# A scan kernel on one core: delta x of half the half-steps transposed on TensorE, and a quarter of their decay multiply on VectorE

### What does this kernel compute?

```python
def _ssm_layer(x, A_log, Dp, W_dbc, W_dt, b_dt):
    A = -jnp.exp(A_log)
    dbc = jnp.einsum('ble,ce->blc', x, W_dbc)
    delta, Bm, Cm = jnp.split(dbc, [DT_RANK, DT_RANK + N_STATE], axis=-1)
    delta = jax.nn.softplus(jnp.einsum('blr,er->ble', delta, W_dt) + b_dt)
    dA = jnp.exp(delta[..., None] * A)
    dBx = (delta * x)[..., None] * Bm[:, :, None, :]
    ...
    y = jnp.einsum('blen,bln->ble', hs, Cm)
    return y + Dp * x
```

### What does the change do?

Delta x of the half-steps with f = 0 is no longer split into limbs beside delta: VectorE writes it to `zt`, TensorE transposes it into `psS`, and ScalarE and VectorE split it there into `u3`, whose rows are (sequence, step) and whose columns are the 64 channels. `um` becomes two tiles: `ua`, the moving operand of the products, has the 64 channels next to each other; `ub`, the stationary operand, keeps its layout. First rounding goes from step 8 to step 9 with the transpose in step 8, the last limb from slot 6 to slot 5. At f = 0 GpSimd multiplies three of the four blocks of the state, and VectorE the fourth (`decay_quarter`), right after its add of the time step before. Weights are loaded per layer into a smaller tile.

```diff
-CZ_STEP, ZA_STEP, ZL_STEP, P0_STEP, P1_STEP = 1, 3, 4, 8, 12
+CZ_STEP, ZA_STEP, ZL_STEP, DT_STEP, P0_STEP, P1_STEP = 1, 3, 4, 8, 9, 12
...
-DL_SLOT, R1_SLOT, P2_SLOT = 2, 4, 6
+DL_SLOT, R1_SLOT, P2_SLOT = 2, 4, 5
...
-        um = [sb(f"um{k}", [128, 6, HALF, T * 4], BF16) for k in range(2)]
+        ua = [sb(f"ua{k}", [128, 4, T * 4, HALF], BF16) for k in range(2)]
+        ub = [sb(f"ub{k}", [128, 2, HALF, T * 4], BF16) for k in range(2)]
...
-        d3 = sb("d3", [128, 5, 3, T * 16], BF16)
+        d3 = sb("d3", [128, 4, 3, T * 16], BF16)
+
+        u3 = sb("u3", [T * 16, 2, 3, HALF], BF16)
...
-        zone, done, bone = slice(0, COLS), slice(COLS, 2 * COLS), slice(2 * COLS, 3 * COLS)
-        both, limbed, b_one = slice(0, 2 * COLS), slice(0, 5 * COLS // 2), slice(5 * COLS // 2, 3 * COLS)
-        ub = nc.dram_tensor("ub", [2, 2, 3, 4, 128, T * 4], BF16, kind="Internal").ap()
+        zone, dx_one, b_all = slice(0, COLS), slice(COLS, 3 * COLS // 2), slice(3 * COLS // 2, 5 * COLS // 2)
+        both, limbed, b_one, turned_dx = slice(0, 2 * COLS), slice(0, 2 * COLS), slice(2 * COLS, 5 * COLS // 2), slice(2 * COLS, 2 * COLS + 128)
+        at0, at1 = slice(0, T * 16), slice(T * 16, COLS)
+        ubd = nc.dram_tensor("ubd", [2, 3, 4, 128, T * 4], BF16, kind="Internal").ap()
+        uad = nc.dram_tensor("uad", [2, 2, 3, 4, T * 4, HALF], BF16, kind="Internal").ap()
...
-                for v in range(2):
-                    sp.dma_start(ub[k, v].rearrange("l x n g -> n (l x) g"), d3[:, 2 + 2 * v].rearrange("p l (x g) -> p (l x) g", x=4)).then_inc(S["s_us"], 16)
-                sp.dma_start(ux[k].rearrange("l n x -> n l x"), d3[:, 3]).then_inc(S["s_ux"], 16)
+                sp.dma_start(ubd[k].rearrange("l x n g -> n (l x) g"), d3[:, 3].rearrange("p l (x g) -> p (l x) g", x=4)).then_inc(S["s_us"], 16)
+                sp.dma_start(ux[k].rearrange("l n x -> n l x"), d3[:, 2]).then_inc(S["s_ux"], 16)
                 sp.wait_ge(S["s_ud"], there)
                 for j in range(3):
                     src = ud[k, j].rearrange("(g e) x -> g (e x)", e=16).unsqueeze(0).broadcast_to([3, 8, 16 * COLS])
                     sp.dma_start(row[k][24 * j:24 * j + 24, :, :], src).then_inc(s_row[k], 16)
+                sp.wait_ge(S["s_q2"], c + 1)
+                sp.dma_start(uad[k].rearrange("b l x g e -> (x g) (b l) e"), u3[:].rearrange("r b l e -> r (b l) e")).then_inc(S["s_ua"], 16)
...
             def limbs_in(c, c0):
 
-                k, there, free, loaded = c0 % 2, snap(sp, c * 32 + 32), snap(sp, c * SLOTS - SLOTS), snap(sp, c * 16 + 16)
+                k, free, there = c0 % 2, snap(sp, c * SLOTS - SLOTS), snap(sp, c * 16 + 16)
+                wait(sp, S["s_dxb"], free, (c0 - 1) * SLOTS)
                 sp.wait_ge(S["s_us"], there)
-                wait(sp, S["s_dxb"], free, (c0 - 1) * SLOTS)
                 for b in range(2):
-                    src = ub[k, 1].rearrange("l x (b n) g -> b (l x) (n g)", b=2)[b].unsqueeze(0).broadcast_to([3, 12, HALF * T * 4])
-                    sp.dma_start(um[k][b:72:2, 4 + b, :, :], src).then_inc(s_um[k], 16)
+                    src = ubd[k].rearrange("l x (b n) g -> b (l x) (n g)", b=2)[b].unsqueeze(0).broadcast_to([3, 12, HALF * T * 4])
+                    sp.dma_start(ub[k][b:72:2, b, :, :], src).then_inc(s_um[k], 16)
+                sp.wait_ge(S["s_ua"], there)
                 for x in range(4):
                     for b in range(2):
-                        src = ub[k, 0, :, x].rearrange("l (b n) g -> b l (n g)", b=2)[b].unsqueeze(1).broadcast_to([3, 3, HALF * T * 4])
-                        sp.dma_start(um[k][2 * x + b:72:8, x, :, :], src).then_inc(s_um[k], 16)
-                sp.wait_ge(S["s_ux"], loaded)
+                        src = uad[k, b, :, x].rearrange("l g e -> l (g e)").unsqueeze(1).broadcast_to([3, 3, HALF * T * 4])
+                        sp.dma_start(ua[k][2 * x + b:72:8, x, :, :], src).then_inc(s_um[k], 16)
+                sp.wait_ge(S["s_ux"], there)
                 sp.dma_start(rdx[k][0:24, :, :], ux[k].rearrange("l (r e) x -> (l r) (e x)", e=16)).then_inc(s_rdx[k], 16)
...
+                    mine = 3 if f == 0 else 4
+                    now = half_step(hb[k], t, f)[:, 0:mine].rearrange("p x a e -> p x (a e)")
                     before = half_step(hb[(k + 2) % 3], T - 1, f) if t == 0 else half_step(hb[k], t - 1, f)
-                    before = before.rearrange("p x a e -> p x (a e)")
+                    before = before[:, 0:mine].rearrange("p x a e -> p x (a e)")
...
+            def turned(j):
+                return u3[:, :, j, :]
+
+            def turned_values():
+                return psS[0:T * 16, turned_dx].rearrange("r (b e) -> r b e", b=2)
+
             def values():
-                return psS[:, limbed].rearrange("p (q x) -> p q x", q=5)
+                return psS[:, limbed].rearrange("p (q x) -> p q x", q=4)
+
+            def decay_quarter(p, p0, k, t):
+                now = hb[k][:, 3, t, :, :]
+                before = hb[(k + 2) % 3][:, 3, T - 1, :, :] if t == 0 else hb[k][:, 3, t - 1, :, :]
+                if t == 0:
+                    dve.wait_ge(S["s_exp"], p * STEPS + STEPS)
+                if t == 0 and p0 in FIRST:
+                    nc.vector.memset(now, 0.0).then_inc(S["s_v"], 1)
+                else:
+                    wait(dve, S["s_h"], p * SLOTS + (2 * t - 1), p0 * SLOTS + 2 * t - 1)
+                    nc.vector.tensor_tensor(now, now, before, ALU.mult).then_inc(S["s_v"], 1)
 
             def period(p, k, ls, p0):
                 c, c0, l2 = p + 2, p0 + 2, ls[3]
                 kx = c0 % 3
+                if ls[1] is not None:
+                    decay_quarter(p, p0, k, 0)
...
                         dve.wait_ge(S["s_u"], n)
+                        if f == 0:
+                            dve.wait_ge(S["s_v"], p * T + (t + 1))
                         nc.vector.tensor_tensor(now, now, new, ALU.add).then_inc(S["s_h"], 1)
+                        if f == 0 and t + 1 < T:
+                            decay_quarter(p, p0, k, t + 1)
...
-                        nc.vector.tensor_tensor(psS[:, done], psS[:, zone], xin[kx][:], ALU.mult).then_inc(S["s_dd"], 1)
+                        nc.vector.tensor_tensor(zt[:, at0], psS[:, at0], xin[kx][:, at0], ALU.mult).then_inc(S["s_dd"], 1)
+                        nc.vector.tensor_tensor(psS[:, dx_one], psS[:, at1], xin[kx][:, at1], ALU.mult).then_inc(S["s_dd"], 1)
                     if s == R1_SLOT:
                         dve.wait_ge(S["s_p0"], c + 1)
+                        dve.wait_ge(S["s_q0"], c + 1)
                         nc.vector.tensor_tensor(values(), values(), limb(0), ALU.subtract).then_inc(S["s_r1"], 1)
+                        nc.vector.tensor_tensor(turned_values(), turned_values(), turned(0), ALU.subtract).then_inc(S["s_r1"], 1)
                     if s == P2_SLOT:
                         dve.wait_ge(S["s_p1"], c + 1)
+                        dve.wait_ge(S["s_q1"], c + 1)
                         nc.vector.tensor_tensor(limb(2), values(), limb(1), ALU.subtract).then_inc(S["s_p2"], 1)
+                        nc.vector.tensor_tensor(turned(2), turned_values(), turned(1), ALU.subtract).then_inc(S["s_q2"], 1)
...
                     if i == P0_STEP and l2 is not None:
 
-                        act.wait_ge(S["s_dd"], c + 1)
+                        act.wait_ge(S["s_dt"], c + 1)
                         if c0 > 0:
                             act.wait_ge(s_row[(c0 - 1) % 2], halves(c - 1, c0 - 1) * ROWS)
-                            act.wait_ge(S["s_us"], c * 32)
+                            act.wait_ge(S["s_us"], c * 16)
                             act.wait_ge(S["s_ud"], c * 32)
                             act.wait_ge(S["s_ux"], c * 16)
+                            act.wait_ge(S["s_ua"], c * 16)
                         nc.scalar.activation(d3[:, :, 0, :], limbs, ACT.Copy).then_inc(S["s_p0"], 1)
+                        nc.scalar.activation(u3[:, :, 0, :], dx_limbs, ACT.Copy).then_inc(S["s_q0"], 1)
                     if i == P1_STEP and l2 is not None:
-                        act.wait_ge(S["s_r1"], c + 1)
+                        act.wait_ge(S["s_r1"], c * 2 + 2)
                         nc.scalar.activation(d3[:, :, 1, :], limbs, ACT.Copy).then_inc(S["s_p1"], 1)
+                        nc.scalar.activation(u3[:, :, 1, :], dx_limbs, ACT.Copy).then_inc(S["s_q1"], 1)
...
-                        last = nc.tensor.matmul(out, um[k][:, 4:6, :, g].rearrange("p b n -> p (b n)"), um[k][:, 0:4, :, g], start=True, stop=True)
+                        last = nc.tensor.matmul(out, ub[k][:, :, :, g].rearrange("p b n -> p (b n)"), ua[k][:, :, g, :], start=True, stop=True)
...
+                    if i == DT_STEP and l2 is not None:
+                        pe.wait_ge(S["s_dd"], c * 2 + 2)
+                        nc.tensor.transpose(psS[0:T * 16, turned_dx], zt[:, at0], ident[:]).then_inc(S["s_dt"], 1)
```

(69 more changed lines are left out.)

### What did one profiled run look like?

One profiled execution on the slowest core, in us unless ns is written; L12 is line 12 of the kernel. 1 busy time (PEld: TensorE's weight loads), 2 busy tenths in 40 slices (PEclk: granted clock), 3 DMA queues, 4 the chain that ended last, 5 costly groups with the idle time before them and its releaser, 6 DMA issues. The chain is left out here.

```text
span 9535.3 us, 165389 instructions
## 1 busy us (share of the span) xinstructions
PE 8195.1 (86%) x49258; PEld 3895.6 (41%) x49258; DVE 5881.3 (62%) x6688; ACT 4772.8 (50%) x10731; POOL 6195.5 (65%) x2676
## 2 busy tenths in 40 slices
PE   6888888888888888888888888888888888878979
PEld 3343433344334334433334444334343344335655
DVE  4666666666666666666666666666666666654348
ACT  4555555555555555555555555555555555533332
POOL 5777777777777777777777777777777777750000
PEclk8878788777887878778888888888888878875559
DMA  3222222222222222222232222222323222220000
GB/s 75 41 41 41 40 42 40 41 40 40 42 40 42 40 41 41 40 41 40 42 59 51 51 51 52 51 51 52 52 51 58 50 50 50 52 52 6 0 0 14
DMA packets 1650303, 405.56 MB, mean 43 GB/s; under 512 B 1497713, under 2 KB 1585364, under 8 KB 1648741
## 3 DMA queue, kind: packets, MB, share of 16 engines
q1 hardware_dynamic: 1649509, 395.03, 22.9%
HBM read 273.29 MB, written 121.48 MB: 41 GB/s over the span
## 5 line engine op out<-in xcount | busy, mean ns | idle before, releaser
L327 POOL TENSOR_TENSOR h<-h 128x1024 f32<-128x1024 f32 x2624 | 6142.0, 2362 | 2298.3 <-DVE h L377 1813.7
L479 ACT ACTIVATE h<-psD 128x480 f32<-128x480 f32 (+1 forms) x6312 | 3484.1, 592 | 3625.9 <-PE psD L566 3549.2
L377 DVE TENSOR_TENSOR h<-h,psX 128x1024 f32<-128x1024 f32 x2630 | 3211.5, 1221 | 1702.4 <-PE psX L509 1123.6
L566 PE MATMUL psD<-row,al 128*128 128x160 bf16 x16832 | 2237.4, 262 | 1047.3 <-ACT h L479 602.8
L509 PE MATMUL psX<-um 128*128 128x256 bf16 x5260 | 2654.4, 639 | 9.0 <-DVE h L377 9.0
L566 PEld LDWEIGHTS psD<-row,al 128*128 128x128 bf16 x16832 | 1505.8, 111 | 2287.8 <-issue 1122.8
L373 DVE TENSOR_TENSOR psX<-psX,bt 128x1024 f32<-128x1024 f32 x1315 | 1617.7, 1230 | 868.2 <-PE psX L512 868.0
L578 PE MATMUL psC<-h,cz 128*32 128x320 f32 x16832 | 1857.7, 519 | 4.5 <-DVE h L377 2.8
L509 PEld LDWEIGHTS psX<-um 128*128 128x128 bf16 x5260 | 665.2, 151 | 1478.2 <-issue 1318.2
L512 PE MATMUL psX<-rdx,sel 128*128 128x256 bf16 x5260 | 994.3, 319 | 87.0 <-issue 71.3
L512 PEld LDWEIGHTS psX<-rdx,sel 128*128 128x128 bf16 x5260 | 476.6, 108 | 1020.0 <-issue 733.0
(11 more groups left out here) (127 smaller groups left out, 4116.7 us busy)
## 6 DMA issues: line engine op xcount, KB each, us to landing
row<-ud SPq DMA_DIRECT2D x789, 120.0 KB
um<-ub SPq DMA_DIRECT2D x526, 90.0 KB
um<-ub SPq DMA_DIRECT2D x2104, 22.5 KB
ud<-d SPq DMA_DIRECT2D x526, 60.0 KB, 1.9
ub<-d SPq DMA_DIRECT2D x526, 60.0 KB, 6.4
y<-ysb SPq DMA_DIRECT2D x1315, 16.0 KB, 2.5
yld<-y SPq DMA_DIRECT2D x450, 40.0 KB
ux<-d SPq DMA_DIRECT2D x263, 60.0 KB, 6.2
```

The lines of the kernel that those rows point to most:

```text
L327: nc.gpsimd.tensor_tensor(now, now, before, ALU.mult).then_inc(S["s_u"], 1)
L377: nc.vector.tensor_tensor(now, now, new, ALU.add).then_inc(S["s_h"], 1)
L479: nc.scalar.activation(hb[ke][:, :, :, :, e0:e0 + ne].rearrange("p a t x e -> p (a t x) e"), psD[i % 2][:, 0:ne * COLS].rearrange("p (e c) ...
L566: last = nc.tensor.matmul(psD[i % 2][:, v * COLS:(v + 1) * COLS], al[:, 16 * q + j + v, :], row[k][:, j + v, :], start=True, stop=True)
```

### What were the times without the change?

| what | value |
| --- | --- |
| time, median of 3 runs (range) | 9544.76 us (9533.81 to 9551.6) |
| profiled execution: its own time, its span | 9537.29 us, 9535.3 us |
| TensorE matmul busy | 8195.1 us (86%) |
| GpSimd busy | 6195.5 us (65%) |
| VectorE busy | 5881.3 us (62%) |
| ScalarE busy | 4772.8 us (50%) |
| DMA, mean rate over the span | 43 GB/s |
| granted TensorE clock of the profiled execution | 0.802 |

### What was expected?

TensorE's program order and delta's DRAM loop were taken to bound the kernel together. Gains of 3.9, 1.2 and 1.5 us less 1.9 make 4.7 us a chunk, 27.6 instead of 32.3: 8310 us, range 7950 to 8750.

### Did it help?

Faster: a run takes 12.4% less time than it did.

| | before | after |
| --- | --- | --- |
| time, median of 8 runs each (range) | 9543.06 us (9522.82 to 9562.43) | 8361.93 us (8342.94 to 8369.23) |
| ratio, 95% interval | 1 | 0.8762 [0.8751, 0.8773] |
| TensorE matmul busy | 8195.1 us (86%) | 6238.6 us (75%) |
| VectorE busy | 5881.3 us (62%) | 7248.0 us (87%) |
| GpSimd busy | 6195.5 us (65%) | 5734.1 us (69%) |

The saving of 1181 us over 263 chunks is 4.5 us a chunk. First the groups of instructions by line and form of the kernel after, 4000 to 4320 us (columns as in the earlier trace rows).

A forecast was written before the change was run, and what follows sets the result against it.

The forecast's parts named there:

- The speed of the products: TensorE, recurrence stage: the four products reading adjacent elements take about 0.7 us instead of 2.02, 6.5 us less a chunk.
- The stationary operand, still strided: Strongest way to the other side: `ub` keeps the products at 2 us, giving 9890 us; slower had chance 0.05.
- How much of it counts: About three of five product groups lie between the wait for `row` and the last limb: 3.9 us a chunk.
- The earlier last limb: Taking delta's last limb a slot earlier, in the loop through DRAM, gives about 1.2 us a chunk.
- The way through DRAM: One of two small-packet stores ahead of the `row` loads goes: about 1.5 us a chunk.
- The work added against it: Transpose, rounding one step later and second set of limb operations cost about 1.9 us a chunk.
- The quarter: VectorE gains five quarters of a 1.22 us operation, about 1.5 us a chunk, yet stays under 27.6 us.

### Why the time was predicted rightly, and what was priced wrongly on the way

The prediction was 8310 us in a range of 7950 to 8750; measured were 8361.93 us. The sum came out because errors in its terms nearly cancelled, and that much of it was luck: the gain without VectorE's part of the decay multiply was forecast too small by about 1 us a chunk, and that part cost 1.3 us where it was taken to cost nothing.

**The main cause.** The kernel is faster because four products at a time take 0.66 us instead of 2.02 us, and because delta's limbs get through DRAM to the next chunk sooner; the part of the multiply moved to VectorE took time back. The kernel before stood against two limits that lay close together: TensorE's program order, with slow products in it, and the loop in which delta's limbs go through DRAM to the next chunk. The change moved both. Reading adjacent elements alone, in the kernel before, gave 600 of the 1181 us. Going back to the strided read in the kernel after cost about 760 us, and taking delta's last limb (the store of which starts the trip through DRAM) one slot later there cost about 790 us. These do not add up to the gain, since each remedy alone leaves the other limit: with the packed read alone TensorE waited 5.3 us a chunk for `row`, with the strided read put back it hardly waited for `row` (9.4 us in 3500) and was busy with products.

**The speed of the products: right.** Four products were put at 0.7 us instead of 2.02 us; they take 0.66 us. The four products from `rdx`, as many columns read in runs of four elements, which took 0.63 us in the kernel before, were a fair guide. The stationary operand, still strided, was named as what might hold the products at 2 us; it did not. The Trainium skill, page "SBUF — State Buffer", section "Door 1: The DMA port swizzle", says that SBUF has lines of 16 bytes and that each access to a new line costs extra. The trace agrees: with 40 bytes from one bf16 element to the next a product of 256 columns took 639 ns, with adjacent elements 311 ns (their records overlap: four took 2.02 and 0.66 us).

**How much of it counts: about a quarter too much.** It was expected that three of the five groups of products, 3.9 us, lie in the loop. The way from the first broadcast to the second rounding shortened by 2.8 us when the read alone was changed, and the time by 2.3 us a chunk; in the kernel after the read was worth 2.9 us a chunk.

**The earlier last limb: right in sign, too small in size.** It was priced at 1.2 us, one add. Moving it back cost 3.0 us a chunk, but in a kernel that has VectorE's quarter of the decay multiply: there the later slot stands behind an add of 1.2 us and a quarter of 1.57 us, and the kernel before had no quarter. The slot's worth without the quarter was not measured by itself; from the kernel before to the kernel after without the quarter, the way from the second rounding to the last limb shortened from 2.76 to 1.01 us.

**The way through DRAM: right in size, not in its reason.** It was to shorten by about 1.5 us, since one of two small-packet stores goes from in front of the `row` loads; it shortened by 1.4 us. But with the store of the turned limbs put in front again it lengthened by only 0.44 us, and the time rose by about 55 us in all. Of the 1.4 us, 0.86 us is that the first `row` load is issued earlier, 2.38 us behind the last limb instead of 3.24 us; 0.52 us of this went when the store was put back (2.90 us). That store moves runs of 64 channels, 128 bytes, where the old one moved runs of 20 elements, 40 bytes, and the kernel after moves 277061 packets fewer, 1053 a chunk. That the fewer packets bring the rest, about 1 us, is a guess: no run changed the packet size alone.

**The work added against it: priced, and not seen.** The transpose, the rounding one step later and the second set of limb operations were put at 1.9 us a chunk, with no row behind the figure. From the first broadcast to the second rounding the kernel after takes 13.03 us with all of them, and the kernel before with the packed read alone 13.01 us without. No run took these operations out by themselves. By these figures this term and the small price of the slot outweigh what was counted too much for the products, and the gain without the quarter came out above the forecast.

**The quarter: the step that failed.** VectorE's part of the decay multiply was priced at a quarter of a 1.22 us operation, 0.3 us, and taken as harmless while VectorE stays under the chunk's 27.6 us. It takes 1.23 us in the mean of 500 to 4000 us. It does not slow the kernel by its size: cut to a sixteenth of its elements it changed the time by 21 us, no more than the runs can tell. It waits for GpSimd's multiply: of 1312 quarters 1238 began while one ran, and ended 0.28 us (median) after that one ended. VectorE's other work in program order waits with it, the last two limbs among it: from the second rounding to the last limb are 2.27 us with the quarter and 1.01 us without. Without the quarter, with GpSimd doing all four blocks again, the kernel took 8027.48 us, about 330 us less, although GpSimd then works longer. So this half of the change cost 1.3 us a chunk, and the other terms together were worth about 5.7 us where 4.7 were forecast. The Trainium skill, page "SBUF — State Buffer", section "Who interferes with whom", says that a VectorE instruction with two SBUF inputs contends with a GpSimd instruction that reads SBUF, and calls the port pair that the two share an exclusive lock. The trace agrees: the adds, which take one input from PSUM, kept their 1.22 us; the quarter, with both in SBUF, waited to the end of the multiply, and GpSimd's three blocks took 2.01 us where they began during a quarter and 1.81 us where none was running at their start.

### What carries over to other kernels?

Before forecasting from one engine's busy time, look for the second limit right behind it: a wait for a DMA of 1.4 us a chunk grew to 5.3 us as soon as the faster read was there. Price an operation that is moved between engines by what runs beside it and by what stands behind it in program order, not by its element count: a multiply that takes 0.42 us with GpSimd idle took 1.23 us in the mean beside GpSimd's work, on the chain of the limbs. And give a row to every term of the sum, those against the change too: here 1.9 us were set against it that no trace showed. Where a moving operand is read with a stride, compare it in the trace with a product of as many columns that reads short runs; the difference is the price of the layout.

### What did the runs show of the hardware that was not expected?

VectorE's multiply with both inputs in SBUF did not share with GpSimd's multiply but waited for its end: 1238 of 1238 that began beside one ended after it, by 0.28 us in the median, and with one sixteenth of the elements by 0.03 us. In the kernel with the strided read, 12 of 1312 quarters went first: they began 0.004 to 0.013 us behind a GpSimd multiply of three blocks and took 0.42 us, and that multiply took 2.09 us instead of 1.81 us. The strided products took the same time at either clock. Busy time, granted clock (the number behind the busy times) and DMA of the kernel before in two stretches, inside a period and behind a wait for `row`:

```profile
4007.00:4014.00 7.00, 6.54 (x55) 3.02 (x56) 4.93 (x6) 5.39 (x11) 5.93 (x4) 1.00 0.01 2
4027.00:4035.00 8.00, 8.00 (x41) 3.93 (x40) 2.12 (x3) 4.49 (x12) 6.26 (x3) 0.50 0.16 50
```

```profile
4029.28 2.02 PE L509 MATMUL psX<-um 128*128 128x256 bf16 x4
...
4034.81 0.98 PE L512 MATMUL psX<-rdx,sel 128*128 128x256 bf16 x4
```

At 1.00, which is 2.4 GHz, four products from `rdx` took 0.63 us, and at 0.50, 1.2 GHz, where TensorE had idled 3.22 us for `row` shortly before, 0.98 us (the clock was 0.50 until 4035.6, close to its end); the four from `um` took 2.02 us in both. The packed products of the kernel after took 0.66 us at 1.00 and 1.07 us at 0.50.
